# Causal mask of the row maxima moved from TensorE to VectorE for two of three query tiles, and one reciprocal pass per sequence

## What was changed

For query tiles 1 and 2 (units 1 to 6 of seven) TensorE no longer adds the mask. VectorE adds it from a table `later` in SBUF while it reads the bank, with one `tensor_tensor_reduce` per head, which also writes the sum back to the bank and hands out the negated maximum; before, one `tensor_reduce` served a unit of one or two heads. Tile 0 stays as it was. Sums of the two halves of the heads are kept in different partitions, added by GpSimd into one tile, and one pass of four reciprocals serves both; two shuffles then spread the result. Both multiplications by the reciprocals are made one step later, in group 2.

```diff
@@ TensorE
+                    whole = t in MASK_ON_READ            # MASK_ON_READ = (1, 2)
+                    last = eng.matmul(ps[0:T[t], m * w:(m + 1) * w], q[rows, slot, t * P:t * P + T[t]],
+                                      k[rows, slot, 0:w], start=(m == 0), stop=whole and m == len(heads) - 1,
+                                      skip_group_check=True)
+                    if whole and m == len(heads) - 1:
+                        last.then_inc(max_scores, 1)
...
-                    if st.maxima:
+                    if st.maxima and MAX_UNITS[u][0] not in MASK_ON_READ:
                         hide_later_keys(g, u)
@@ ScalarE, keep
-                    eng.activation(sum_of[e][:, :], bank_pv[e][:, 0:S], ACT.Copy, scale=strip_half[:, 1 - e:2 - e])
+                    q = 2 * (1 - e) + half
+                    eng.activation(sum_of[e][:, :], bank_pv[e][:, 0:S], ACT.Copy, scale=strip_quarter[:, q:q + 1])
@@ VectorE
-                HALF_1_AT, HALF_0_AT = (10, 11, 12, 13, 16), (22, 24, 25, 26, 27)
+                eng.wait_ge(later_set, 1)
+                RECIP_AT, SPREAD_AT = (10, 11, 12, 13), (16, 17)
...
                     t, heads = MAX_UNITS[u]
+                    if t in MASK_ON_READ:
+                        wait_alone(eng, max_scores, st.at(1, GROUPS * UNITS, n + 1), passed_dve)
+                    else:
+                        eng.wait_ge(max_scores, st.at(1, GROUPS * UNITS, n + 1))
...
-                    eng.tensor_reduce(dst, src, AX.X, ALU.max, negate=True).then_inc(max_taken, 1)
+                    if t in MASK_ON_READ:
+                        at = P * (NT - 1 - t)
+                        for m in range(len(heads)):
+                            last = eng.tensor_tensor_reduce(out=src[:, m, :], in0=src[:, m, :],
+                                                            in1=later[0:T[t], at:at + w], scale=-1.0, scalar=-MASKED,
+                                                            op0=ALU.add, op1=ALU.min, accum_out=dst[:, m:m + 1])
+                        last.then_inc(max_taken, 1)
+                    else:
+                        eng.tensor_reduce(dst, src, AX.X, ALU.max, negate=True).then_inc(max_taken, 1)
...
+                def reciprocals(st, piece):
+
                     if piece == 0:
-                        wait_alone(eng, joined, st.at(shift, 2, half + 1), passed_dve)
+                        wait_alone(eng, joined, st.at(-1, 2, 2), passed_dve)
+                        if 0 <= st.real - 2:
+                            eng.wait_ge(recip_spread, st.at(-2, 2, 2))
+                    cols = slice(piece * (S // 4), (piece + 1) * (S // 4))
+                    eng.reciprocal(recip[:, cols], sums[:, cols]).then_inc(recip_done, 1)
+
+                def spread(st, half):
+
+                    wait_alone(eng, recip_done, st.at(-1, 4, 4), passed_dve)
+                    if 0 <= st.real - 2:
+                        wait_alone(eng, attn_done, st.at(-2, 2, 2), passed_dve)
+
+                    rows = [(16 if i < 16 else 0) + 8 * half + i % 8 for i in range(32)]
+                    eng.stream_shuffle(recip_of[half][:, :], recip[:, :], rows).then_inc(recip_spread, 1)
@@ GpSimd
+                    eng.tensor_tensor(attn_raw[half][:, :], attn_of[0][:, :], attn_of[1][:, :], ALU.add)
+                    ins = eng.tensor_tensor(sums_of[half][:, :], sum_of[0][:, :], sum_of[1][:, :], ALU.add)
+                    if half == 0:
+                        ins.then_inc(joined, 1)
+                    else:
+                        ins.then_inc(second_sums, 1)
+                        eng.wait_ge(second_sums, st.at(shift, 1, 1))
+                        eng.tensor_tensor(sums[:, :], sums_of[0][:, :], sums_of[1][:, :], ALU.add).then_inc(joined, 1)
...
+                            mask(st, g, 2)
+                            mask(st, g, 1)
+                        if g == 2 and st.finish:
+                            normalise(st, 0)
+                            normalise(st, 1)
+                        if st.attend:
+                            mask(st, g, 0)
```

More of the change, by code:

```diff
@@ L118, in attention_phase @@
         causal = sb("causal", [P, 2, 4, P], BF16)
+        later = sb("later", [P, NT * P])
         band = sb("band", [P, BAND])
         strip_half = sb("strip_half", [P, 2])
+        strip_quarter = sb("strip_quarter", [P, 4])
         minus_half = sb("minus_half", [P, NT])
@@ L157, in attention_phase @@
         sum_of = [sb(f"sum_of_{e}", [P, S]) for e in ("even", "odd")]
-        attn_raw = sb("attn_raw", [P, S])
-        sums_swapped = sb("sums_swapped", [P, S])
+        attn_raw = [sb(f"attn_raw{h}", [P, S]) for h in range(2)]
+        sums_of = [sb(f"sums_of{h}", [P, S]) for h in range(2)]
         sums = sb("sums", [P, S])
         recip = sb("recip", [P, S])
+        recip_of = [sb(f"recip_of{h}", [P, S]) for h in range(2)]
         attnT = sb("attnT", [P, 2, S])
@@ L188, in attention_phase @@
         joined = sem("joined")
-        sums_ready = sem("sums_ready")
+        second_sums = sem("second_sums")
         recip_done = sem("recip_done")
+        recip_spread = sem("recip_spread")
         attn_done = sem("attn_done")
@@ L235, in attention_phase @@
             bias_ps = sem("bias_ps")
+            later_set = sem("later_set")
             MIX_LOADS, QKV_LOADS, LATE_LOADS = 16 * 6, 16 * 5, 16 * 3
@@ L269, in _ @@
                 eng.memset(own_row[:, :, :], 0.0).then_inc(zeroed, 1)
-                eng.wait_ge(zeroed, 3)
+                eng.memset(later[:, :], 0.0).then_inc(zeroed, 1)
+                eng.wait_ge(zeroed, 4)
                 eng.affine_select(out=ident[:, :], in_=ident[:, :], compare_op=ALU.not_equal, fill=1.0,
@@ L286, in _ @@
                 eng.wait_ge(idents, 9)
+                eng.affine_select(out=later[:, :], in_=later[:, :], compare_op=ALU.is_ge, fill=MASKED,
+                                  base=P * (NT - 1), pattern=[[-1, NT * P]], channel_multiplier=1)\
+                    .then_inc(later_set, 1)
                 eng.memset(minus_half[:, :], -0.5)
@@ L348, in _ @@
                 link(eng.tensor_reduce(strip_half[:, :], ident[:, :].rearrange("p (j e f) -> p e j f", j=4, e=2),
+                                       AX.XY, ALU.add))
+                link(eng.tensor_reduce(strip_quarter[:, :], ident[:, :].rearrange("p (j q f) -> p q j f", j=4, q=4),
                                        AX.XY, ALU.add))
@@ L460, in attention_phase @@
         KEYS_OF = [P, 2 * P, S]
+        MASK_ON_READ = (1, 2)
         with nc.Block() as block:
@@ L574, in scores_for_max @@
                     rows, slot = slice(64 * (g % 2), 64 * (g % 2) + 64), 4 * (g // 2) + heads[m]
-                    eng.matmul(ps[0:T[t], m * w:(m + 1) * w], q[rows, slot, t * P:t * P + T[t]],
-                               k[rows, slot, 0:w], start=(m == 0), stop=False, skip_group_check=True)
+                    whole = t in MASK_ON_READ
[4 more added lines that the diff above has]
+                        last.then_inc(max_scores, 1)
                 def hide_later_keys(g, u):
@@ L789, in maxima @@
                     n = g * UNITS + u
-                    eng.wait_ge(max_scores, st.at(1, GROUPS * UNITS, n + 1))
                     t, heads = MAX_UNITS[u]
+                    if t in MASK_ON_READ:
+                        wait_alone(eng, max_scores, st.at(1, GROUPS * UNITS, n + 1), passed_dve)
+                    else:
+                        eng.wait_ge(max_scores, st.at(1, GROUPS * UNITS, n + 1))
                     hf, e = g // 2, g % 2
@@ L842, in out_sum @@
                     last.then_inc(dense_read, 1)
-                def gather_sums(st, half, shift, piece):
+                def reciprocals(st, piece):
                     if piece == 0:
-                        wait_alone(eng, joined, st.at(shift, 2, half + 1), passed_dve)
[L849 to L855, removed]
+                        wait_alone(eng, joined, st.at(-1, 2, 2), passed_dve)
[9 more added lines that the diff above has]
+                    eng.stream_shuffle(recip_of[half][:, :], recip[:, :], rows).then_inc(recip_spread, 1)
                 def step(st):
@@ L867, in step @@
                             take_lo(st, "maxT1", maxT[1][0:8, 1, :], maxT[0][0:8, 1, :], 8)
-                        if st.finish and n in HALF_1_AT:
-                            gather_sums(st, 1, -1, HALF_1_AT.index(n))
+                        if st.finish and n in RECIP_AT:
+                            reciprocals(st, RECIP_AT.index(n))
+                        if st.finish and n in SPREAD_AT:
+                            spread(st, SPREAD_AT.index(n))
                         if st.maxima and n in (7, 27):
@@ L882, in step @@
                             take_lo(st, "maxT0", maxT[1][0:8, 0, :], maxT[0][0:8, 0, :], 8)
-                        if st.attend and n in HALF_0_AT:
-                            gather_sums(st, 0, 0, HALF_0_AT.index(n))
                         if st.finish and n in (23, 24):
```

(30 more changed lines are left out.)

## What the kernel has to compute

```python
h, hd = (N_HEADS, HEAD_DIM)                      # 16, 16
q = (x @ wq + bq).reshape(b, s, h, hd).transpose(0, 2, 1, 3)
k = (x @ wk + bk).reshape(b, s, h, hd).transpose(0, 2, 1, 3)
v = (x @ wv + bv).reshape(b, s, h, hd).transpose(0, 2, 1, 3)
scores = jnp.einsum('bhqd,bhkd->bhqk', q, k) / jnp.sqrt(jnp.float32(hd))
causal = jnp.tril(jnp.ones((s, s), dtype=bool))
scores = jnp.where(causal, scores, -jnp.inf)
weights = jax.nn.softmax(scores, axis=-1)
attn = jnp.einsum('bhqk,bhkd->bhqd', weights, v)
```

## Where the time went without the edit

| | |
|---|---|
| median of three runs (lowest, highest) | 2246.04 us (2238.32, 2248.32) |
| profiled execution, its span | 2244.55 us, 2242.8 us |
| PE, DVE, ACT, POOL busy over the span | 85%, 62%, 43%, 43% |
| score matmuls for the maxima, all 32 sequences | 1536, 48 a step |

### One profiled run, no edit

How to read it: one execution, slowest core, us unless ns; L and a number is a source line. 1 busy time by engine, 2 the same in 40 slices (tenths; PEclk the granted TensorE clock), 3 DMA queues, 4 the chain that set the end, 5 groups by cost and what they waited for, 6 DMA issues and landing times. The chain is left out here.

```text
span 2242.8 us, 49086 instructions
## 1 busy us (share of the span) xinstructions
PE 1912.3 (85%) x14417; PEld 1409.8 (63%) x14418; DVE 1393.9 (62%) x3805; ACT 971.3 (43%) x2062; POOL 957.4 (43%) x1315
## 2 busy tenths in 40 slices
PE   4899999999999999999999993887887858867772
PEld 3676777777776777777777652554455548766662
DVE  3368787878777787878778743555565533434343
ACT  1156565656556565656556552222222214323331
POOL 3034444444343444444344442555545432555445
PEclk7589999999999999999999975999999979888886
DMA  2233433433333333334333325222222126878775
GB/s 63 65 109 129 122 130 122 134 115 130 123 122 127 123 129 121 134 115 131 121 122 123 115 91 131 85 86 85 85 83 87 62 97 209 253 236 260 224 231 157
DMA packets 214514, 291.08 MB, mean 130 GB/s; under 512 B 44854, under 2 KB 176666, under 8 KB 214426
## 3 DMA queue, kind: packets, MB, share of 16 engines
q1 hardware_dynamic: 168634, 183.07, 26.4%
q0 software_dynamic: 18048, 49.31, 7.0%
q10 hardware_dynamic: 27744, 57.68, 6.8%
HBM read 83.25 MB, written 129.69 MB: 95 GB/s over the span
## 5 line engine op out<-in xcount | busy, mean ns | idle before, releaser
L797 DVE TENSOR_REDUCE neg_max<-bank 120x1 f32<-120x376 f32 (+2 forms) x896 | 526.5, 597 | 258.4 <-PE bank L589 247.3
L722 ACT ACTIVATE probs<-bank 128x376 f32<-128x376 f32 (+2 forms) x896 | 454.4, 522 | 304.1 <-PE bank L607 297.8
L575 PE MATMUL bank<-k_rows,q_rows 64*128 64x128 f32 (+2 forms) x1536 | 429.2, 351 | 51.0 <-DVE neg_max L797 26.3
L607 PE MATMUL bank<-q_rows,k_rows 64*120 64x120 f32 (+2 forms) x1536 | 394.0, 341 | 2.8 <-ACT probs L722 2.6
L575 PEld LDWEIGHTS bank<-k_rows,q_rows 64*128 64x128 f32 (+1 forms) x1536 | 239.3, 188 | 207.6 <-DVE neg_max L797 67.7
L908 POOL TENSOR_SCALAR_AFFINE_SELECT probs<-probs 128x512 f32<-128x512 f32 (+1 forms) x384 | 233.9, 628 | 283.1 <-ACT probs L722 283.1
L589 PE MATMUL bank<-causal,own_row 64*120 64x120 bf16 (+4 forms) x1792 | 278.4, 236 | 0.0
L2060 POOL DMA_INDIRECT y_got<-y_sorted,p_route x188 | 181.4, 965 | 216.7 <-DMA p_route<-route_dram 86.0
L1709 POOL DMA_INDIRECT x_sorted<-r_normed,route x188 | 183.6, 977 | 199.5 <-DVE route L1562 147.8
L607 PEld LDWEIGHTS bank<-q_rows,k_rows 64*128 64x128 f32 (+1 forms) x1536 | 224.7, 186 | 8.8 <-ACT probs L722 5.4
L589 PEld LDWEIGHTS bank<-causal,own_row 64*128 64x128 bf16 (+2 forms) x1792 | 179.7, 117 | 28.5
(11 more groups left out here) (204 smaller groups left out, 3808.5 us busy)
## 6 DMA issues: line engine op xcount, KB each, us to landing
x_sorted<-zeros ACTq DMA_DIRECT2D x32, 816.0 KB, 3.9
y_sorted<-zeros ACTq DMA_DIRECT2D x32, 816.0 KB, 4.5
x_rows<-x_sorted SPq DMA_DIRECT2D x51, 512.0 KB
y_sorted<-p_y_rows SPq DMA_DIRECT2D x51, 512.0 KB
q_rows<-q_flat_hi SPq DMA_DIRECT2D x256, 94.0 KB
k_rows<-k_flat_hi SPq DMA_DIRECT2D x256, 94.0 KB
q_rows<-q_flat_lo SPq DMA_DIRECT2D x128, 94.0 KB
k_rows<-k_flat_lo SPq DMA_DIRECT2D x128, 94.0 KB
```

The lines of the kernel that those rows point to most:

```text
L575: eng.matmul(ps[0:T[t], m * w:(m + 1) * w], q[rows, slot, t * P:t * P + T[t]], k[rows, slot, 0:w], start=(m == 0), stop=False, skip_group_ ...
L607: last = eng.matmul(ps[0:T[t], m * w:(m + 1) * w], k[64 * c:64 * c + 64, slot, t * P:t * P + T[t]], q[64 * c:64 * c + 64, slot, t * P:S], ...
L722: eng.activation(probs[g % 2][0:T[t], first:first + len(heads), OFF[t]:OFF[t] + w], bank_exp[n % 2][0:T[t], 0:len(heads) * w].rearrange("k ...
L797: eng.tensor_reduce(dst, src, AX.X, ALU.max, negate=True).then_inc(max_taken, 1)
```

## On the chip

The kernel now needs 3.4% more time.

The changed kernel takes 2315.6 us (2311.57 to 2328.27, 9 runs) where the kernel before takes 2239.45 us (10 runs beside it): a ratio of 1.0344, 95% interval 1.032 to 1.0369, so 76 us slower. The profiled executions are 76.8 us apart (spans of 2319.6 and 2242.8 us).

A forecast was written before the change was run, and what follows sets the result against it. TensorE was taken to bound the attention loop; after the change it and VectorE would both need about 34 us a step. A 36.2 us step saves 2.6 us over 32 steps: 2246 - 83 = 2163 us, between 2105 and 2240.

The forecast's parts named there:

- gain on TensorE: In the attention loop, 24 mask pairs a step leave TensorE: at least 4.1 us a step saved, about 34.5 left.
- The mechanism named for the slower side: New VectorE instruction at 0.85 us each: VectorE needs 40.9 us a step, about 2313 us in total; slower had chance 0.16.
- The forecast of 33.9 us: VectorE's work per attention-loop step after the change: 13.7 us kept plus 20.2 us for 32 new instructions.
- The break-even price: Cost of each new VectorE instruction in the attention loop at which the change neither gains nor loses: near 0.76 us.
- the step of 36.2 us: Expected attention-loop step after the change, from 38.8 us; 2.6 us saved over 32 steps makes 83 us.
- the allowance that the prediction made by judgement for the two banks: Attention-loop step put at 36.2 us, though both engines need about 34, since two banks between them prevent a perfect fit.
- VectorE's reciprocals: In the attention loop VectorE loses four reciprocals of 0.73 us a step, part of 16.9 us taken from it.
- the third addition on GpSimd: Addition of about 1 us on GpSimd in the attention loop, claimed to be off the path.
- TensorE set the pace: In the attention loop before the change, TensorE is the limit: busy 776.5 of 800 us, VectorE 630.3.

## Afterwards

### Why the prediction was wrong

**The main cause is the loading of VectorE's instructions.** The change made VectorE's loop 365 instructions long (241 before), and it came to lie where VectorE stood still at every turn, at the top of the loop and again right behind its first maximum, 3.1 us each on average, while the instruction queue carried 115 packets instead of 51. During these stops TensorE ran out of work, and its granted clock was 0.81 over the 17.7 us around them. The loop's 13 turns took 83.85 us each instead of 77.60, 81 us in all, against a measured loss of 76 us. With 12 empty instructions ahead of the loop, and nothing else touched, the changed kernel ran without a stop at 1.0044 times the kernel before, instead of 1.0344. The reverse holds too: the kernel before, with 45 empty instructions a step, took 1.0241 times its time in one place and 1.0016 times 48 instructions further on. This is the first step of the prediction that failed: it added up the engines' work and a margin for their waits on each other, and put the fetching of a longer loop's instructions at nothing, without a reason. By these ratios (an estimate: 1.0044 x 2239 = 2249 us) the stops account for about 67 of the 153 us between the forecast of 2163 us and the measured 2315.6; the other 86 are a gain on TensorE that did not come, which is treated below.

The Trainium skill, "Runtime: NRT & Kernel Launch", section "Instruction fetch mechanics", states the rule that was missing: an engine keeps a small window of its instruction stream, and a taken branch to a place outside it waits for a fetch; the window it gives is 512 instructions for most engines, in blocks of 256. The stops at the jump back and the packets (115 against 51) agree. The block doesn't: the changed kernel's loop of 365 stops as it was built and 40 instructions further on, and runs free 12 further on, which blocks of 256 with two of them held don't allow. In the trace of the changed kernel a third, smaller stop of 0.5 us follows in every turn, 130 instructions behind the top, exactly 128 behind the second. Stretches of 128, of which a loop may touch three, fit the traces of all eight kernels that were run; that is an inference from these runs, not a reading of the hardware.

**The mechanism named for the slower side was wrong, though its time came out right.** The prediction said that the strongest way to a slower kernel was a dear new instruction, 0.85 us each, which gives 2313 us. That this lies so near the measured 2315.6 us is luck. The instruction takes 0.45 to 0.55 us, with an overlapped 0.14 us for its result, and VectorE's work per step fell from 30.6 to 29.8 us (611.5 / 20.5 steps, in the changed kernel with the 12 empty instructions). The forecast of 33.9 us was too high. The break-even price, too, is 0.78 us by the prediction's own figures, (38.8 - 13.7) / 32, and not 0.76.

**The gain on TensorE was over-sized, and the step of 36.2 us failed.** The prediction took 0.17 us for a mask pair, from its start to that of the next product, and called the sum of 24 pairs, 4.1 us a step, the least that TensorE would save. It also took these 4.1 us off the step of 38.8, which leaves 34.7 and not the 34.5 it went on with, where TensorE's busy time was 37.7. Leaving the masks out without adding anything to VectorE lowered that busy time from 37.7 to 35.1 us a step, by 2.6. The gap from start to start held time that passes without the mask too: without it the next product still began 0.37 us after the scores, with it 0.44, so a pair of the third tile ahead of such a product was worth 0.07. And of these 2.6 us only 1.1 reached the step (38.8 to 37.7 us, 39 us of the total): the rest turned into waits of TensorE, about half of it for the maxima, so the allowance that the prediction made by judgement for the two banks, 36.2 us instead of 34, was too small. TensorE's waits for the maxima, in 800 us, in the kernel before, without the masks, and with the masks added on VectorE and no stops:

```profile
PE bank L575 <- DVE neg_max L797: 13.9, 41, 0.4
PE bank L576 <- DVE neg_max L800: 29.5, 73, 0.6
PE bank L593 <- DVE neg_max L826: 46.1, 104, 0.9
```

In the last of these, the changed kernel with the 12 empty instructions, the step is back at 39.0 us on average (800 / 20.5). The sums made no difference alone, so it is the masked read, with its separate waits, that took the remaining gain back. That its maximum arrives later (0.47 us and then 0.14, where one reduction took 0.53; 0.87 us for the two heads of the second tile, where it took 0.68) is the likely reason, but no run isolated it.

**What held.** VectorE's reciprocals were off the path, and the third addition on GpSimd cost nothing: with the sums alone changed, the kernel took 1.001 times the time (0.998 to 1.0039). That TensorE set the pace before held in part: less work on it shortened the step, but by 1.1 of 2.6 us.

### What to carry to other kernels

Before moving work between engines inside a loop, count the instructions that it adds to the engine that takes it, waits and result reads included: a loop that just outgrows what the engine seems to keep cost 3.4 to 6.2 us at each turn here, and a few empty instructions ahead of it decided whether it did. An idle time at the top of every turn that has no releaser, with more packets in the instruction queue, is the sign. And price what a short instruction is worth by the distance of its neighbours with and without it, not by its own gap. Between engines that share only two buffers, expect part of what is saved to come back as waits.

### What was not expected of the hardware

- VectorE's loops of 331 and 365 instructions ran without a stop in one place each and stopped in others: 3.4 us a turn at 331, and 6.2 us or 3.4 us at 365, by place. The loop of 241 did not stop in the place it had.
- Behind the stop at the top of the loop, a second one stood 2 instructions further on in the changed kernel (3.1 us on average) and 13 further on in the kernel before with 45 empty instructions a step (1.4 us). Where the same point of the instruction stream comes to lie 90 instructions behind the top, in the changed kernel with 40 empty ones ahead, no stop shows there; the one of 0.4 us stands 128 behind that point. So what was in hand seems to hide the fetch, in part or wholly.
- A packet of the instruction queue is 0.94 MB / 115 = 8.2 kB. By the 64 bytes that the Trainium skill gives for one instruction ("Vector Engine (DVE) Microarchitecture Reference", section 1.2) that is an estimate of 128 instructions, the distance that the second and third stops of the changed kernel kept.
